# Attention layers of a graph network written out without loops: chunks of 24 tiles, two tiles to a product bank, transposed selections from ScalarE

## The edit

The hardware loop of a layer goes: all chunks are written out, so that waits, tile numbers and offsets are constants. A chunk has 24 tiles (18 of them, then one of 8). ScalarE makes the transposed selections itself, from a row of the edges' places that SyncE loads broadcast to all partitions (a new table, stored once), and TensorE's transposes and ScalarE's copies go. Products go to four banks of two tiles each, with one signal for two tiles. The scores of a chunk are taken in one or two instructions after its last look-up. Several small copies in the softmax go: the scans read the transposed rows and columns in place, and ScalarE writes the exponential twice. VectorE loads the windows' first nodes twelve at a time, before the weighing of a chunk and after its first half. Of the removed lines, which stand in the kernel above, the diff shows only short ones.

```diff
...
+CH = 24
...
+    f.products = [m.banks[i] for i in (0, 1, 2, 4)]
     f.attention = m.banks[3][:, 0:2 * RF].rearrange("p (b h t) -> p b h t", b=2, h=H1)
...
+CHUNKS = [(t, min(CH, T - t)) for t in range(0, T, CH)]
+NC, NG, NQ = len(CHUNKS), T // KF, T // 2
...
+    for c, (t, n) in enumerate(CHUNKS):
+        b = c % 2
+        if c >= 2:
+            sp.wait_ge(f.on_asked, asked(layer, c - 2, TOTALS))
+        for h in range(H1):
+            at = h * (CH + 1)
+            sp.dma_start(f.flags[at:at + n, b, :, :].rearrange("p f e -> p (f e)"),
+                         m.run_flags[t:t + n, :, :].rearrange("t f e -> t (f e)")).then_inc(f.flags_in[b], 16)
+        for kind in range(4):
+            at = kind % 2
+            sp.dma_start(by_head(f.through[:, b, kind])[:, :, at:at + n],
+                         m.through_flags[kind:kind + 1, t:t + n].unsqueeze(1).to_broadcast([1, H1, n])
+                         ).then_inc(f.flags_in[b], 16)
+        for g in groups_of(c):
+            if g >= 2:
+                sp.wait_ge(f.on_turned, NG * layer + g - 1)
+            sp.dma_start(f.loc_row[:, g % 2, :], m.loc_rows[0:1, g * KF * P:(g + 1) * KF * P].to_broadcast([P, KF * P])
+                         ).then_inc(f.row_in[g % 2], 16)
+            if g >= J:
+                sp.wait_ge(f.on_ald, NG * layer + g - J + 1)
+            first = first_nodes(m, ENGINE.SP, g * KF, KF)
+            for k in range(KF):
+                sp.dma_start(f.window[:, g % J, k, :], m.dst_table[bass.ds(first[k], P), :]
+                             ).then_inc(f.window_in[g % J], 16)
 
 
 def fused_scalar(m, act, step, layer):
 
     f, a = m.fz, m.ag
...
+
+    def choose(g):
+
+        if g >= JF:
+            act.wait_ge(f.on_product, NQ * layer + 2 * (g - JF) + 2)
+        at = g % JF * KF
         for k in range(KF):
-            last = act.activation(m.sel[:, at + k, :], a.iota, ACT.Abs, scale=-1.0, bias=a.loc[:, bass.ds(g * KF + k, 1)])
+            t = g * KF + k
+            last = act.activation(m.sel[:, at + k, :], a.iota, ACT.Abs, scale=-1.0, bias=a.loc[:, t:t + 1])
         step(last)
         sel = m.sel[:, at:at + KF, :]
         act.activation(sel, sel, ACT.Relu, scale=-1.0, bias=1.0).then_inc(f.on_chosen, 1)
 
...
+    def turn(g):
+
+        if g >= 3:
+            act.wait_ge(f.on_ald, NG * layer + g - 2)
+        act.wait_ge(f.row_in[g % 2], f.row0 + 16 * (NG // 2 * layer + g // 2 + 1))
+        out = f.turned[:, g % 3].rearrange("p k e -> p (k e)")
+        step(act.activation(out, f.loc_row[:, g % 2, :], ACT.Abs, scale=-1.0, bias=m.n.cols[:, 16:17]))
+        act.activation(out, out, ACT.Relu, scale=-1.0, bias=1.0).then_inc(f.on_turned, 1)
 
     if not layer:
         a.begun.receive(act)
-        act.sem_inc(f.on_copied, 1)
     f.begun.receive(act)
...
+    for c in range(NC):
+        groups = groups_of(c)
+        for i, g in enumerate(groups):
+            turn(g)
+            if i < 2:
+                choose(g)
+        act.wait_ge(f.on_shifted, NC * layer + c + 1)
+        act.activation(f.first, f.shift, ACT.Exp)
+        act.activation(f.grown, f.shift, ACT.Exp)
+        act.activation(f.shrunk, f.gap, ACT.Exp).then_inc(f.on_grown, 1)
+        for g in groups[2:]:
+            choose(g)
 
 
 def fused_tensor(m, pe, layer):
 
     f = m.fz
-    groups, tiles, chunks = NC * GC * layer, T * layer, NC * layer
     cells = m.ident[0:RF, 0:RF]
     one = m.ident[0:1, 0:1]
 
...
+    def look(c, g):
+
+        if c:
+            pe.wait_ge(f.on_scored, NC * layer + c)
+        pe.wait_ge(f.on_turned, NG * layer + g + 1)
+        pe.wait_ge(f.window_in[g % J], f.window0 + 16 * KF * (NG // J * layer + g // J + 1))
         for k in range(KF):
...
+            last = pe.matmul(f.reached[:, g * KF + k - CHUNKS[c][0], :], f.turned[:, g % 3, k, :],
+                             f.window[:, g % J, k, :], start=True, stop=True)
         last.then_inc(f.on_ald, 1)
 
...
+    def produce(q):
+
+        g = q // 2
+        if q % 2 == 0:
+            pe.wait_ge(f.on_chosen, NG * layer + g + 1)
+            pe.wait_ge(f.on_weighed, NG * layer + g + 1)
+        if q >= 4:
+            pe.wait_ge(f.on_added, T * layer + 2 * (q - 4) + 2)
+        for i in range(2):
+            at = (2 * q + i) % RING
+            for half in range(2):
+                last = pe.matmul(f.products[q % 4][:, (2 * i + half) * P:(2 * i + half + 1) * P],
+                                 m.rows[:, at, half * P:(half + 1) * P], m.sel[:, at, :], start=True, stop=True)
         last.then_inc(f.on_product, 1)
 
...
+    f.begun.receive(pe)
+    for c in range(NC):
+        old = list(pairs_of(c - 1)) if c else []
+        groups = list(groups_of(c))
+        for i, g in enumerate(groups):
+            for q in old[2 * i:2 * i + 2] if i < 4 else []:
+                produce(q)
+            look(c, g)
+        for q in old[2 * len(groups):8]:
+            produce(q)
+        pe.wait_ge(f.on_scored, NC * layer + c + 1)
         pe.transpose(f.x, f.cells.rearrange("p h t -> p (h t)"), m.ident).then_inc(f.on_answered, 1)
         ends_to_rows(f.ends, ENDS, c)
...
+        rows_to_cols(f.chained[c % 2], CHAIN, f.cols, c)
+        for q in old[8:10]:
+            produce(q)
+        pe.wait_ge(f.on_grown, NC * layer + c + 1)
         pe.transpose(f.grown_back, f.grown, cells)
...
+        for q in old[10:11]:
+            produce(q)
         ends_to_rows(f.sum_ends, SUM_ENDS, c)
...
+        for q in old[11:12]:
+            produce(q)
+        rows_to_cols(f.sums_chained[c % 2], SUM_CHAIN, f.sum_cols, c)
+        pe.wait_ge(f.on_asked, asked(layer, c, TOTALS))
         pe.transpose(f.total_back, f.total, cells)
         for half in range(2):
             out = pe.matmul(f.factor[:, half:half + 1], f.ratio[:, half * P:(half + 1) * P], one, start=True, stop=True)
         out.then_inc(f.on_answered, 1)
...
+    for q in pairs_of(NC - 1):
+        produce(q)
 
 
 def fused_vector(m, dve, step, layer, slope, least, guard):
 
     f = m.fz
...
+
+    def score(c):
+
+        t, n = CHUNKS[c]
+        for g in groups_of(c):
+            dve.wait_ge(f.landed[g % JF], f.landed0[g % JF] + 16 * KF * (NG // JF * layer + g // JF + 1))
+        dve.wait_ge(f.on_ald, NG * layer + (t + n) // KF)
+        begin = t
+        while begin < t + n:
+            at = begin % RING
+            end = min(t + n, begin + RING - at)
+            step.mark(dve.tensor_tensor(f.scores[:, begin - t:end - t, :], m.rows[:, at:at + end - begin, D:ROWS],
+                                        f.reached[:, begin - t:end - t, :], ALU.add))
+            begin = end
+        step.wait()
+        scores = f.scores[:, 0:n, :]
+        dve.scalar_tensor_tensor(f.cells[:, :, 0:n].rearrange("p h k -> p k h"), scores, slope, scores,
+                                 ALU.mult, ALU.max).then_inc(f.on_scored, 1)
+
+    def weigh(c, g):
+
+        at, t = g % JF * KF, g * KF - CHUNKS[c][0]
         rows = m.rows[:, at:at + KF, 0:D].rearrange("p k (h d) -> p k h d", h=H1)
-        edges = f.attention[:, b, :, i * KF:(i + 1) * KF].rearrange("p h k -> p k h")
+        edges = f.attention[:, c % 2, :, t:t + KF].rearrange("p h k -> p k h")
         dve.tensor_tensor(rows, rows, edges.unsqueeze(3).to_broadcast([P, KF, H1, D // H1]), ALU.mult
                           ).then_inc(f.on_weighed, 1)
 
...
+        dve.wait_ge(f.on_answered, answered(layer, c, X_IN))
+        uses = [len(range(i, NC, 2)) for i in range(2)][b] * layer + c // 2 + 1
+        dve.wait_ge(f.flags_in[b], 16 * (H1 + 4) * uses)
         step(dve.tensor_tensor_scan(f.first, starts, f.x, -BIG, *ops))
         step(dve.tensor_tensor_scan(f.second[:, ::-1], before_end[:, ::-1], f.first[:, ::-1], -BIG, *ops))
         dve.tensor_copy(f.ends, f.second[:, 0:P:P - 1]).then_inc(f.on_asked, 1)
...
+        if old:
+            add(pairs[6], first)
+
+        dve.wait_ge(f.on_answered, answered(layer, c, ROWS_IN))
+        step(dve.tensor_copy(carried, before))
+        chain(c, through[:, 0:2], chained, ops, -BIG, CHAIN)
+        step(dve.tensor_tensor(f.gap, before, by_head(chained[:, 0:RF])[:, :, 0], ALU.subtract))
         step.mark(dve.tensor_scalar(f.gap, f.gap, 0.0, None, ALU.min))
...
+        if old:
+            weigh(c - 1, groups[4])
+            add(pairs[7], first)
+
+        dve.wait_ge(f.on_answered, answered(layer, c, COLS_IN))
+        step(dve.scalar_tensor_tensor(f.first, led, f.cols[:, 1:2], f.second, ALU.add, ALU.max))
+        step(dve.scalar_tensor_tensor(f.most, leads, f.cols[:, 0:1], f.first, ALU.add, ALU.max))
         dve.tensor_tensor(f.shift, f.x, f.most, ALU.subtract).then_inc(f.on_shifted, 1)
...
+        if old:
+            weigh(c - 1, groups[5])
+            add(pairs[8], first)
+
+        dve.wait_ge(f.on_grown, NC * layer + c + 1)
         step(dve.tensor_tensor_scan(f.second, goes_on, f.first, 0.0, ALU.mult, ALU.add))
```

(144 more changed lines are left out.)

250 lines of the change are left out of this document (51 added, 199 removed).

## The program it belongs to

```python
def _gat_layer(x, src, dst, W, a_s, a_d, b, num_nodes):
    H, F = a_s.shape
    h = (x @ W).reshape(num_nodes, H, F)
    al_s = jnp.einsum('nhf,hf->nh', h, a_s)
    al_d = jnp.einsum('nhf,hf->nh', h, a_d)
    e = jax.nn.leaky_relu(al_s[src] + al_d[dst], 0.2)
    emax = jax.ops.segment_max(e, dst, num_segments=num_nodes)
    emax = jnp.where(jnp.isfinite(emax), emax, 0.0)
    ee = jnp.exp(e - emax[dst])
    denom = jax.ops.segment_sum(ee, dst, num_segments=num_nodes)
    alpha = ee / (denom[dst] + 1e-16)
    out = jax.ops.segment_sum(alpha[:, :, None] * h[src], dst, num_segments=num_nodes)
    return out.reshape(num_nodes, H * F) + b
```

## The kernel as it stood

| | |
|---|---|
| time, median of 3 | 6543.97 us (6539.79 to 6544.52) |
| profiled execution, its own time | 6532.49 us |
| its span | 6530.6 us |
| TensorE (PE) busy | 4094.1 us, 63% |
| VectorE (DVE) busy | 3904.2 us, 60% |
| GpSimd (POOL) busy | 3131.5 us, 48% |
| ScalarE (ACT) busy | 1995.0 us, 31% |
| mean granted TensorE clock | 0.711 |

### One profiled run, no edit

How to read it: one execution, slowest core, us unless ns; L and a number is a source line. 1 busy time by engine, 2 the same in 40 slices (tenths; PEclk the granted TensorE clock), 3 DMA queues, 4 the chain that set the end, 5 groups by cost and what they waited for, 6 DMA issues and landing times.

```text
span 6530.6 us, 101000 instructions
## 1 busy us (share of the span) xinstructions
PE 4094.1 (63%) x22516; PEld 3641.1 (56%) x22516; DVE 3904.2 (60%) x9586; ACT 1995.0 (31%) x4998; POOL 3131.5 (48%) x3142
## 2 busy tenths in 40 slices
PE   5888635552455586176767257677766767677767
PEld 3888624441355564166666246666656666566666
DVE  4765436668744432566666556666656666566666
ACT  2111123331333244233333033333233333333333
POOL 0377747776477700254552005554345555255552
PEclk9555567776667798577777576777777777677776
DMA  3223176662133200333331213333233333233332
GB/s 114 65 91 88 51 136 200 196 195 80 51 92 92 86 16 5 93 87 79 81 82 47 38 36 93 82 79 79 65 88 82 82 83 82 67 87 81 82 80 62
DMA packets 653583, 551.25 MB, mean 84 GB/s; under 512 B 464269, under 2 KB 548498, under 8 KB 652407
## 3 DMA queue, kind: packets, MB, share of 16 engines
q0 software_dynamic: 140800, 357.94, 19.7%
q1 hardware_dynamic: 512488, 190.61, 12.5%
HBM read 505.95 MB, written 42.23 MB: 84 GB/s over the span
## 4 chain that ended last, share of the span: by engine, by line
PE 29%; DVE 24%; POOL 20%; issue 16%; DVEq 5%; DMA 3%; ACT 2%; SPq 1%; ACTq 0%; POOLq 0%; PEldq 0%
POOL sb_rows L521 13%; PE bank_low L1964 12%; POOL sorted_edges L486 7%; DVE sb_sums L2074 6%; PE bank_high L1952 5%; DVEq L1812 3%; PE bank_high L1942 2%; PE bank_low L1237 2%; DVE sb_rows L2066 2%; PE bank_high L1508 1%; PE bank_low L1022 1%; DVE sb_sums L870 1%; PE bank_low L1519 1%; DVE sb_sums L2167 1%; PE bank_high L1237 1%
## 5 line engine op out<-in xcount | busy, mean ns | idle before, releaser
L1843 POOL DMA_INDIRECT sb_rows<-row_table,sb_src_i x1760 | 1664.3, 946 | 2512.9 <-DMA dst_table<-sb_w 1046.6
L1964 PE MATMUL bank_low<-sb_sel,sb_rows 128*128 128x128 f32 x7040 | 1319.1, 347 | 310.5 <-DVE sb_rows L2066 226.9
L1964 PEld LDWEIGHTS bank_low<-sb_sel,sb_rows 128*128 128x128 f32 x7040 | 1178.5, 253 | 391.2 <-issue 243.1
L2074 DVE TENSOR_TENSOR sb_sums<-sb_sums,bank_low 128x256 f32 x1760 | 740.2, 421 | 524.8 <-PE bank_low L1964 228.2
L1896 ACT ACTIVATE sb_sums<-bank_high 128x512 f32<-128x512 f32 x440 | 263.2, 598 | 1518.0 <-PE bank_high L1942 1439.8
L521 POOL DMA_INDIRECT sb_rows<-v_table,sb_src_i x440 | 512.3, 1164 | 235.2 <-issue 130.1
L2066 DVE TENSOR_TENSOR sb_rows<-sb_rows,bank_low 128x1024 f32<-128x1024 f32 x440 | 526.8, 1214 | 127.6 <-issue 124.0
L1952 PE MATMUL bank_high<-sb_sums 128*128 128x4 f32 x3520 | 545.1, 278 | 69.7 <-issue 58.4
L1952 PEld LDWEIGHTS bank_high<-sb_sums 128*128 128x128 f32 x3520 | 540.1, 234 | 84.3 <-issue 59.8
L1886 ACT ACTIVATE sb_sel<-sb_w 128x128 f32<-128x128 f32 x1760 | 556.8, 389 | 97.0 <-DVE sb_sums L2183 97.0
L521 POOL DMA_INDIRECT sb_rows<-k_table,sb_src_i x440 | 491.6, 1117 | 193.6 <-issue 134.1
(11 more groups left out here) (385 smaller groups left out, 6781.8 us busy)
## 6 DMA issues: line engine op xcount, KB each, us to landing
sb_sums<-q_table SPq DMA_DIRECT2D x440, 128.0 KB
sb_rows<-in_dst_row SPq DMA_DIRECT2D x55, 512.0 KB, 3.8
sb_rows<-row_table,sb_src_i POOLq DMA_INDIRECT x1760, 2.8
sb_sums<-dst_table SPq DMA_DIRECT2D x1760, 2.0 KB
sb_sums<-run_flags SPq DMA_DIRECT2D x352, 70.0 KB
sb_rows<-in_efT SPq DMA_DIRECT2D x55, 260.0 KB
row_table<-sb_h SPq DMA_DIRECT2D x4, 2843.8 KB
sb_sums<-sorted_edges SPq DMA_DIRECT2D x55, 144.0 KB, 3.1
```

Of the source, the lines that this page charges most:

```text
L1843: pool.indirect_dma_start(out=m.rows[:, t % RING, :], out_offset=None, in_=m.row_table[:, :], in_offset=bass.IndirectOffsetOnAxis(ap=m.src ...
L1964: last = pe.matmul(m.banks[t % 3][:, half * P:(half + 1) * P], m.rows[:, at, half * P:(half + 1) * P], m.sel[:, at, :], start=True, stop=True)
L2074: dve.tensor_tensor(w, w, m.banks[t % 3][:, 0:2 * P].rearrange("p (f c) -> p f c", f=2), ALU.add).then_inc(f.on_added, 1)
```

## A guess before measuring

No single engine was taken to bound the attention layers; 22 chunks of 37 us (814 us) become 18 of 39.5 plus about 30 us (741 us). Four times 73 us saves 292 us: 6,250 us, range 6,080 to 6,430.

## Measured

The kernel now needs 8.0% less time.

| | before | after |
|---|---|---|
| time, median | 6541.88 us | 6015.47 us |
| profiled execution, its own time | 6532.49 us | 6017.91 us |
| its span | 6530.6 us | 6016.1 us |
| PE busy | 4094.1 us | 3609.7 us |
| DVE busy | 3904.2 us | 3587.4 us |

The ratio is 0.9197, 95% interval 0.9181 to 0.9213: 526 us less, where 292 us were forecast, and outside the range of 6,080 to 6,430 us.

A forecast was written before the change was run, and what follows sets the result against it.

The forecast's parts named there:

- the turn of the loop: Attention layers' loop: listed among what goes, 3.56 us every second chunk, part of it hidden behind TensorE.
- the 37 us a chunk: Attention layers before the change: a chunk of 20 tiles, about 17 us waiting for TensorE and about 20 us softmax.
- The load of twelve numbers: VectorE, before a chunk's first weighing: twelve register loads at once add about 2.8 us, by what a second one adds.
- what the larger chunk adds to the softmax half: Softmax half, chunk of 24 tiles: one more weighing (1.2 us) and two additions (1.3 us with the wait), 2.5 us more.
- the transposes: TensorE, first half of a chunk: four groups at 0.5 to 0.95 us each go, about 2.7 us less.
- the loads and copies: VectorE, softmax half: some seven register loads and five small copies (estimated 1 us) go, together about 4 us less.
- The 1.7 us for new waits: Whole chunk of 24 tiles: 1.7 us added to the halves' 19.3 and 18.5 us, giving 39.5 us.
- The way to a slower kernel: Code without loops fetched all along: VectorE stops twice a chunk, 76 chunks add 541 us, about 6,790 us; slower 0.13.

## Looking back

### Why the prediction was right in direction and short in size

**Main cause.** The kernel became 526 us faster, and two causes of about equal size make it up. Writing out the loops of the kernel before, with nothing else changed, gave 248 us (6295.39 us). The other 278 us came with the rest of the change, and nearly all of it goes again when VectorE's small loads and trailing waits and TensorE's transposes are put back into the changed kernel (274 us, 6289.09 us). So the second cause is work taken off these two engines. Its size is less sure than the first: the loads put back are 488 us of VectorE's queue, where the kernel before had 371 us, and the small copies, the banks of two tiles and the later scores were not tried alone. The chunk of 24 tiles is not a third cause in itself: with chunks of 20 and a better place for four products the changed kernel took 6035.28 us, 20 us more.

Below, a chunk has two halves: the first half, in which TensorE makes products and look-ups, and the softmax half, in which VectorE scans.

**The step that failed: the loop.** The prediction named the turn of the loop, 3.56 us every second chunk, said that part of it was hidden, and then took nothing for it off the 37 us a chunk, which contain it. It also did not count that in a loop waits and loads are preceded by instructions that work out their number. Their share shows in the softmax half, where no turn lies: written out, it went from 18.6 to 17.2 us, and additions that stood 0.64 us apart stood 0.55 us apart. The first half lost as much. Both together are 2.7 us a chunk on 88 chunks. The turns alone are at most 115 us of the 248: VectorE's queue made 36 of them, at 2.7 to 4.2 us.

**Luck in the rest.** The forecast of 292 us, which lacks the term for the loop, stands beside the 278 us that are left without it. That is in part luck, for its other terms were off in both directions. Two costs were put too high, the load of twelve numbers and what the larger chunk adds to the softmax half, and two gains too, the transposes and, as far as it was measured, the loads and copies.

**The load of twelve numbers** was put at 2.8 us, from what a second number adds to a load of one (0.23 us). It took 1.03 us. A second number is no measure for the others: in the kernel before, a load of two took 0.53 us, but one of four 0.35 us and one of eight 0.59 us. The load of four, which that kernel makes twice a chunk, was there to be read. On 76 chunks the difference is an estimated 135 us.

**What the larger chunk adds to the softmax half**, one more weighing and two more additions, was put at 2.5 us. Between chunks of 20 and of 24 in the changed kernel this half grew by 1.7 us, with one more weighing and even four more additions.

**The 1.7 us for new waits** was a guess for something that does exist. 51 times in 76 chunks VectorE waits last for gathered rows, 378 us in all, not for TensorE: GpSimd needs 1.25 us a tile, 30 us of a chunk of 36.4.

**The transposes** were put at 2.7 us of TensorE's time in each first half, four groups of them. In the chunk read, only three groups stood in that half, 1.93 us (0.95, 0.49 and 0.49). Adding 24 a chunk to the changed kernel cost 84 us, 1.1 us a chunk: VectorE's wait for gathered rows fell from 378 to 146 us and its wait for TensorE rose from 80 to 362 us, so most of them ran while VectorE would have waited for gathers.

**The loads and copies in the softmax half** were put at 4 us. The loads and trailing waits put back cost 2.2 us a chunk, 162 us in all, all of it in that half. What the copies are worth is open.

**Parts that do not add.** With chunks of 20 the changed kernel took 6303 us, the same as the kernel before with its loops written out, although it has none of the transposes and few of the loads. The gain went into the first half, where the change makes 16 products and the kernel before 13: the softmax half was 3.1 us shorter and the first half 3.0 us longer. Moving two pairs of products, four tiles, back into the softmax half gave 268 us, 3.5 us in each first half. The products themselves are 1.9 us of that. The rest goes with TensorE's clock, an estimated 1.6 us for 3.3 us less at half speed: it was high only after more than 9 us in 80 of 84 bursts without the move, and in 30 of 84 with it. The change as made, with chunks of 24, leaves four pairs in the softmax half by itself, and there it was so late in 23 of 72 bursts. So it suffered less from this, but was not free of it; whether another place of the products would make it faster was not tried. What brings the high clock sooner stays open: TensorE was busy for 9.0 of 15 us before one early burst and for 7.5 of 16 us before a late one, but in the kernel with the products moved it was as busy before late bursts (9.1 of 14.3 us) as before early ones (8.8 of 14.4 us).

**The way to a slower kernel** was that code without loops must be fetched all along. Nothing of it shows: the written-out kernel before was faster in both halves. The Trainium skill, "Runtime: NRT & Kernel Launch", section "Instruction fetch mechanics", says that prefetch is sequential and that a taken branch to a target outside the two resident blocks waits for a fetch; it names this as a reason to unroll. The traces fit this, though they do not show the fetch: each of the 36 turns of the layers' loops stopped VectorE for 2.7 to 4.2 us, behind a branch that itself shows 0.05 to 0.07 us, while the short loops elsewhere in the same kernel went on within 0.4 us. In the same layers written out, no stop of VectorE for which the trace names no wait reached 2 us.

### What to carry to other kernels

Give the loop a line of its own in the sum: its turn, read in a chunk that has one, and the queue time of the waits and loads whose number is worked out, read from the gaps between instructions that follow one another; here the two were 2.7 us of a 36.6 us chunk. When two engines alternate, an engine freed in one phase is worth only as much as the other limits in that phase leave (here gathers, which hid most of the transposes). Spread a bunched engine's work into its idle phase before changing tile sizes: here it shortened the burst twice, by the work and by the clock. Read the price of a bulk load from a bulk load: here four numbers were cheaper than two.

### What the runs showed of the hardware

- Loads of register values on VectorE's queue took, in the median, 0.31 us for one, 0.53 us for two, 0.35 us for four, 0.59 us for eight and 0.85 us for twelve (kernel before, 860 loads, and kernel after, 148).
- The turn of a layer's loop stopped VectorE for 2.7 to 4.2 us between its branch and its next instruction (36 turns; 3.56 us in the chunk shown). Behind the other 66 branches of its loops in the same kernel, those of short loops and the last of each layer, the next instruction came within 0.38 us.
- Additions that depend on each other through a semaphore stood 0.55 us apart with constants and 0.64 us apart with register values, for 0.42 us of work each.
- TensorE's four-tile group took 3.75 us at 1.2 GHz and 1.89 us at 2.4 GHz. In the changed kernel with chunks of 20 the high clock came after more than 9 us in 80 of 84 bursts, and with four products moved into the phase before in 30 of 84, with all others within 6 us. With 24 transposes a chunk added to the changed kernel it was within 6 us in all 72.
